# A third, narrow PSUM buffer and another order of products in the steps of a recurrent kernel

**Profiler page.** One profiled execution on the slowest core, in us unless ns is written; L12 is line 12 of the kernel. 1 busy time (PEld: TensorE's weight loads), 2 busy tenths in 40 slices (PEclk: granted clock), 3 DMA queues, 4 the chain that ended last, 5 costly groups with the idle time before them and its releaser, 6 DMA issues. The chain is left out here.

```text
span 3032.2 us, 38055 instructions
## 1 busy us (share of the span) xinstructions
PE 2696.3 (89%) x13672; PEld 1747.0 (58%) x13672; DVE 1636.5 (54%) x2390; ACT 986.8 (33%) x1811; POOL 1120.0 (37%) x879
## 2 busy tenths in 40 slices
PE   6889999999788799999999999877989989997877
PEld 4556666655455375666656766545656655664445
DVE  2668777877640433434434334215777777777622
ACT  2224333332222433524435334212323333332212
POOL 2766766667320000000000000015676757675300
PEclk9999999999899899999999999888999999998999
DMA  5566544444423200010000000044544444455224
GB/s 179 163 157 159 128 121 124 131 120 116 130 67 145 95 19 23 8 31 17 15 30 1 30 24 1 7 173 110 140 139 126 129 122 116 121 130 151 58 90 160
DMA packets 136939, 288.30 MB, mean 95 GB/s; under 512 B 11040, under 2 KB 54176, under 8 KB 135728
## 3 DMA queue, kind: packets, MB, share of 16 engines
q1 hardware_dynamic: 136752, 285.81, 33.1%
HBM read 241.76 MB, written 44.02 MB: 94 GB/s over the span
## 5 line engine op out<-in xcount | busy, mean ns | idle before, releaser
L1133 DVE TENSOR_TENSOR_SCAN r_ring<-V,r_ring 128x512 f32<-128x512 f32 x512 | 593.5, 1206 | 191.3 <-ACT V L891 179.1
L965 POOL TENSOR_TENSOR r_ring<-r_ring,r_kT 128x1020 f32<-128x1020 f32 x256 | 603.4, 2357 | 0.0
L979 POOL TENSOR_TENSOR r_ring<-r_ring,r_rT 128x1024 f32<-128x1024 f32 x96 | 226.1, 2355 | 204.5 <-DVE r_ring L1133 204.3
L1601 POOL TENSOR_TENSOR l_xnew<-l_xtok,l_b 128x512 f32<-128x512 f32 x16 | 19.9, 1266 | 707.5 <-DMA x_after<-l_xnew 665.0
L954 POOL TENSOR_TENSOR r_m<-r_m,r_ext 128x1024 f32<-128x1024 f32 x80 | 173.7, 2172 | 252.9 <-DVE r_m L1113 252.9
L1315 PE MATMUL D<-l_xnT,l_w 128*128 128x256 f32 x1024 | 240.4, 390 | 13.2 <-DVE l_hidden L1657 7.3
L1393 PE MATMUL D<-l_w,l_hidden 128*128 128x512 f32 x512 | 232.1, 598 | 0.8 <-DVE l_hidden L1657 0.8
L1315 PEld LDWEIGHTS D<-l_xnT,l_w 128*128 128x128 f32 x1024 | 193.0, 193 | 65.8 <-issue 25.4
L1528 ACT ACTIVATE l_probs<-l_probs,l_small 128x512 f32<-128x512 f32 x256 | 182.4, 713 | 120.8 <-DVE l_small L1634 118.7
L727 PE MATMUL O<-r_ring,red 128*32 128x256 f32 x2048 | 166.3, 399 | 52.3 <-POOL r_ring L979 31.3
L1138 DVE TENSOR_TENSOR r_ring<-r_ring,O 128x1024 f32<-128x1024 f32 x160 | 195.3, 1221 | 11.8 <-ACT O L901 6.4
(11 more groups left out here) (215 smaller groups left out, 4724.3 us busy)
## 6 DMA issues: line engine op xcount, KB each, us to landing
r_ring<-v_rows SPq DMA_DIRECT2D x256, 512.0 KB
x_after<-r_xr SPq DMA_DIRECT2D x16, 512.0 KB, 6.8
l_w<-in_l_w SPq DMA_DIRECT2D x2, 4096.0 KB, 25.1
v_rows<-r_vb SPq DMA_DIRECT2D x256, 31.9 KB
r_xin<-in_x SPq DMA_DIRECT2D x8, 512.0 KB, 9.1
r_gc<-in_ctxT SPq DMA_DIRECT2D x8, 512.0 KB, 11.2
r_xr<-in_x SPq DMA_DIRECT2D x8, 512.0 KB, 8.3
l_xtok<-x_after SPq DMA_DIRECT2D x8, 512.0 KB, 3.7
```

The source lines that it names most:

```text
L965: pool.tensor_tensor(kv[:, :, 1:T], kv[:, :, 1:T], kT[parity][:, c:c + 1, 0:T - 1].broadcast_to([P, 4, T - 1]), ALU.mult).then_inc(s["kv"], 1)
L979: pool.tensor_tensor(ring[g % RING][:, :, :], ring[g % RING][:, :, :], rT[st.parity][:, g // 4:g // 4 + 1, :].broadcast_to([P, 4, T]), ALU ...
L1133: dve.tensor_tensor_scan(half, wrep[:, :], half, 0.0, ALU.mult, ALU.add)\
```

**Old kernel.**

- median of 3 runs: 3048.25 us (3039.22 to 3056.0)
- profiled execution: 3034.01 us, span 3032.2 us
- granted TensorE clock, mean: 0.959 of full speed
- TensorE busy: 2696.3 us (89%)
- VectorE busy: 1636.5 us (54%)
- ScalarE busy: 986.8 us (33%)
- GpSimd busy: 1120.0 us (37%)
- VectorE scans (L1133), 512 of them: 1206 ns each
- VectorE multiplies by r (L1138), 160: 1221 ns each
- GpSimd multiplies by r (L979), 96: 2355 ns each

**Task.**

```python
def block(x, state, ...):                       # per batch, 256 tokens
    xa = ln(x)
    sx = shift(xa) - xa                         # token before, less this one
    xxx = tanh((xa + sx * maa_x) @ maa_w1)      # 5 fields of 32
    xk, xw, xv, xr, xg = xa + sx * (maa_stack + xxx[f] @ maa_w2[f])
    w = exp(-exp(time_decay + tanh(xw @ td_w1) @ td_w2))
    r, k, v, g = xr @ Wr.T, xk @ Wk.T, xv @ Wv.T, silu(xg @ Wg.T)
    for t in tokens:                            # 32 heads of 16 x 16
        a = k_t[:, None] * v_t[None, :]
        out_t = r_t @ (u * a + s)
        s = a + w_t[:, None] * s
    x1 = x + (groupnorm(out) * g) @ Wo.T
    xc = ln(x1); xk2, xr2 = mixes of xc and its shift
    return x1 + sigmoid(xr2 @ Wfr.T) * (square(relu(xk2 @ Wfk.T)) @ Wfv.T)
```

**Change tried.** Two jobs write only 256 columns, `A_PD1` (decay and gate, first product) and `F_W1`. They get the guest bank as a third, narrow buffer, and the other eighteen take `D0` and `D1` in turn. `A_XG` moves from TensorE's slot 12 to 10, `F_XT` from 13 to 12, `A_PR` from 12 to 13, `F_W1` from 15 to 14, ahead of `A_CF`. The statistics and the normalising of the coming input (`V_LN1`) move forward: VectorE from slot 10 to 6, GpSimd from 11 to 7, ScalarE from 13 to 10. GpSimd multiplies group 11 by r in place of group 9. Guest pieces of slot 14 go to 13 in the early and steady steps. TensorE gets waits that keep the guest pieces and the two narrow jobs apart in the shared bank. The centring of the v weights in the first step goes in four pieces instead of two.

```diff
-JOBS = (..., A_PD1, C_WO, A_PD2, A_PR, A_XG, F_XT, A_CF, F_W1)
+JOBS = (..., A_PD1, C_WO, A_XG, A_PD2, F_XT, A_PR, F_W1, A_CF)
-BUFFER = {A_XK: 0, G_PG: 1, D_XT: 0, ..., A_XR: 0, D_FV: 1,
-          A_PD1: 0, C_WO: 1, A_PD2: 0, A_PR: 1, A_XG: 0, F_XT: 1, A_CF: 0, F_W1: 1}
+NARROW = 2
+BUFFER = {A_PD1: NARROW, F_W1: NARROW, **{j: i % 2 for i, j in enumerate(j for j in JOBS if j not in (A_PD1, F_W1))}}
 PE_SLOTS = [[A_XK, G_PG], [D_XT, A_PK], [C_OT], [D_FR], [A_XV], [D_FK], [A_XW], [A_PV], [],
-            [A_XR, D_FV, A_PD1, C_WO], [], [A_PD2], [A_PR, A_XG], [F_XT, A_CF], [], [F_W1]]
-ACT_SLOTS = [[], [G_PG, D_XT], [V_SQUARE, A_PK, C_OT], [], [D_FR], [D_FK], [], [A_PV], [], [], [A_PD1], [A_PD2],
-             [A_PR, V_NORM2], [V_LN1], [F_XT], [F_W1]]
-DVE_SLOTS = [[A_XK], [G_PG, D_XT], [], [], [C_OT, A_XV], [], [A_XW], [], [], [A_XR, D_FV],
-             [V_LN1, C_WO, V_LN2], [], [], [A_PR, A_XG], [F_XT], [A_CF]]
-POOL_SLOTS = [[A_XK], [], [], [], [A_XV], [], [A_XW], [], [], [], [A_XR, V_LN2], [V_LN1], [], [A_XG], [], []]
+            [A_XR, D_FV, A_PD1, C_WO], [A_XG], [A_PD2], [F_XT], [A_PR], [F_W1, A_CF], []]
+ACT_SLOTS = [[], [G_PG, D_XT], [V_SQUARE, A_PK, C_OT], [], [D_FR], [D_FK], [], [A_PV], [], [], [V_LN1, A_PD1], [A_PD2],
+             [V_NORM2], [F_XT], [A_PR], [F_W1]]
+DVE_SLOTS = [[A_XK], [G_PG, D_XT], [], [], [C_OT, A_XV], [], [A_XW, V_LN1], [], [], [A_XR, D_FV],
+             [C_WO, A_XG, V_LN2], [], [], [F_XT], [A_PR], [A_CF]]
+POOL_SLOTS = [[A_XK], [], [], [], [A_XV], [], [A_XW], [V_LN1], [], [], [A_XR, V_LN2], [A_XG], [], [], [], []]
-R_ON_POOL = (2, 4, 8, 9, 13, 14)
+R_ON_POOL = (2, 4, 8, 11, 13, 14)
-GUEST_SLOTS = ({1: (2, 4, 6, 8, 12, 14), 2: (2, 8, 10, 14), ...
-               {0: (2, 4, 6, 8, 10, 14), 1: (2, 4, 6, 8, 10, 14), 2: (2, 8, 10, 14), ...
-PRODUCT_SLOTS = ({-1: (13, 14), 0: (2, 3, 5, 8, 10, 11)}, {})
+GUEST_SLOTS = ({1: (2, 4, 6, 8, 12, 13), 2: (2, 8, 10, 13), ...
+               {0: (2, 4, 6, 8, 10, 13), 1: (2, 4, 6, 8, 10, 13), 2: (2, 8, 10, 13), ...
+PRODUCT_SLOTS = ({-1: (12, 13), 0: (2, 3, 5, 8, 10, 11)}, {})
...
+        narrow = guest_bank[:, 0:T]
...
         def target(st, j):
             at = buffer(st.first_t, j)
-            return D[at], dcm[at]
+            return (narrow, None) if at == NARROW else (D[at], dcm[at])
...
                 def free(st, j):
...
+                    if j in (A_PD1, F_W1):
+                        slot = [j in x for x in PE_SLOTS].index(True)
+                        ahead = [p for p in pieces_here if (p.t, p.slot) < (st.first_t, slot)]
+                        if ahead or layer:
+                            earlier = ahead[-1].made + 1 if ahead else pieces_here[0].made
+                            pe.wait_ge(s["guest_read"], st.at(earlier, 8))
...
+                def after_narrow(st, slot):
+                    if in_step(st.first_t, F_W1) and slot >= 14:
+                        pe.wait_ge(s["tanh1"], up_to(st.n(-2), 8, 8))
+                    elif in_step(st.first_t - 1, F_W1):
+                        pe.wait_ge(s["tanh1"], up_to(st.n(-1), 8, 8))
+                    if in_step(st.first_t, A_PD1) and slot >= 9:
+                        pe.wait_ge(s["tanh_d"], up_to(st.n(-1), 4, 4))
...
                 def guest_piece(st, p):
+                    after_narrow(st, p.slot)
```

More of the change, by code:

```diff
@@ L30 @@
 NPAR = 11
-JOBS = (A_XK, G_PG, D_XT, A_PK, C_OT, D_FR, A_XV, D_FK, A_XW, A_PV, A_XR, D_FV, A_PD1, C_WO, A_PD2, A_PR,
-        A_XG, F_XT, A_CF, F_W1) = range(20)
+JOBS = (A_XK, G_PG, D_XT, A_PK, C_OT, D_FR, A_XV, D_FK, A_XW, A_PV, A_XR, D_FV, A_PD1, C_WO, A_XG, A_PD2,
+        F_XT, A_PR, F_W1, A_CF) = range(20)
 NJ = len(JOBS)
@@ L40 @@
 END_JOBS = (C_OT, D_FV, C_WO, E_XT, E_FK, E_FR, E_FV)
-BUFFER = {A_XK: 0, G_PG: 1, D_XT: 0, A_PK: 1, C_OT: 0, D_FR: 1, A_XV: 0, D_FK: 1, A_XW: 0, A_PV: 1, A_XR: 0, D_FV: 1,
-          A_PD1: 0, C_WO: 1, A_PD2: 0, A_PR: 1, A_XG: 0, F_XT: 1, A_CF: 0, F_W1: 1}
+NARROW = 2
+BUFFER = {A_PD1: NARROW, F_W1: NARROW, **{j: i % 2 for i, j in enumerate(j for j in JOBS if j not in (A_PD1, F_W1))}}
 LAST_BUFFER = {G_PG: 1, D_XT: 0, C_OT: 1, D_FR: 0, C_WO: 1, D_FK: 0, D_FV: 1, E_XT: 0, E_FK: 1, E_FR: 0}
@@ L87 @@
 FIRST_DECAY_AT = 13
-GUEST_SLOTS = ({1: (2, 4, 6, 8, 12, 14), 2: (2, 8, 10, 14), 6: (2, 8, 10, 14), 7: (1, 3, 5, 7, 9, 11, 13, 14), B: range(8)},
-               {0: (2, 4, 6, 8, 10, 14), 1: (2, 4, 6, 8, 10, 14), 2: (2, 8, 10, 14), 6: (2, 8, 10, 14),
+GUEST_SLOTS = ({1: (2, 4, 6, 8, 12, 13), 2: (2, 8, 10, 13), 6: (2, 8, 10, 14), 7: (1, 3, 5, 7, 9, 11, 13, 14), B: range(8)},
+               {0: (2, 4, 6, 8, 10, 13), 1: (2, 4, 6, 8, 10, 13), 2: (2, 8, 10, 13), 6: (2, 8, 10, 14),
                 7: (1, 3, 5, 8, 11, 14), B: range(4)})
-PRODUCT_SLOTS = ({-1: (13, 14), 0: (2, 3, 5, 8, 10, 11)}, {})
+PRODUCT_SLOTS = ({-1: (12, 13), 0: (2, 3, 5, 8, 10, 11)}, {})
 STREAMED = range(2, 7)
@@ L131, in order @@
     return {B - 1: LAST_JOBS, B: END_JOBS}.get(t, JOBS)
-FIRST_BUFFERS = {t: {j: i % 2 for i, j in enumerate(j for j in JOBS if in_step(t, j))} for t in (-1, 0, 1)}
+FIRST_BUFFERS = {t: {A_PD1: NARROW, F_W1: NARROW,
+                     **{j: i % 2 for i, j in enumerate(j for j in JOBS if in_step(t, j) and j not in (A_PD1, F_W1))}}
+                 for t in (-1, 0, 1)}
 def buffer(t, j):
@@ L329, in rwkv_layer @@
         wrep, guest_bank = k["V"]
+        narrow = guest_bank[:, 0:T]
         v_rows_of = [x[:, :].rearrange("p (o n) -> p o n", n=E) for x in (c0, c1)]
-        centred_out = [k["VV"][:, :].rearrange("p (i n) -> p i n", n=E), D[0][:, :, :]]
+        centred_out = [D[0][:, 0, :], D[0][:, 1, :], wrep, k["O"][0][:, :]]
         pieces_here = PIECES[layer]
@@ L622, in dense @@
                         for c in range(NC):
-                            m = pe.matmul(dt_[:, 0, 0:T], w1[:, c, 0:P], cm(xin[st.parity])[:, c, :],
+                            m = pe.matmul(dt_[:, :], w1[:, c, 0:P], cm(xin[st.parity])[:, c, :],
                                           start=(c == 0), stop=(c == NC - 1))
@@ L639, in dense @@
                                 rows = slice(DM * half, DM * half + DM)
-                                pe.matmul(dt_[rows, 0, 0:T], td1[:, c, rows], cm(mixed_in(st, 2))[:, c, :],
+                                pe.matmul(dt_[rows, :], td1[:, c, rows], cm(mixed_in(st, 2))[:, c, :],
                                           start=(c == 0), stop=(c == NC - 1))
-                            m = pe.matmul(dt_[of_gate, 0, 0:T], w1[:, c, P:P + DM], cm(xin[1 - st.parity])[:, c, :],
+                            m = pe.matmul(dt_[of_gate, :], w1[:, c, P:P + DM], cm(xin[1 - st.parity])[:, c, :],
                                           start=(c == 0), stop=(c == NC - 1))
@@ L658, in centre_v_weights @@
                     for i, dst in enumerate(centred_out):
[L659 to L663, removed]
+                        for o in range(NC):
+                            m = pe.matmul(dst[:, o * P:(o + 1) * P], v_rows_of[o // 2][:, o % 2, i * P:(i + 1) * P],
+                                          centre[:, :], start=True, stop=True)
                         m.then_inc(s["wv_made"], 1)
@@ L735, in body @@
                         pe.wait_ge(s["weights_a"], up_to(layer, 16 * 5, 16 * 5))
-                        pe.wait_ge(s["wv_centred"], up_to(layer, 2, 2))
+                        pe.wait_ge(s["wv_centred"], up_to(layer, NC, NC))
                     ended = iter(st.pieces())
@@ L820, in dense @@
                         if st.first_t == -2:
[L821 to L824, removed]
+                            for i in range(NC):
+                                act.wait_ge(s["wv_made"], up_to(layer, NC, i + 1))
+                                act.activation(wv[:, i, :], centred_out[i], ACT.Copy).then_inc(s["wv_centred"], 1)
                     elif j == F_W1:
@@ L827, in dense @@
                             for half in range(2):
-                                act.activation(th[DD * half:DD * half + DM, f, :], dt_[f * DM:(f + 1) * DM, 0, 0:T],
+                                act.activation(th[DD * half:DD * half + DM, f, :], dt_[f * DM:(f + 1) * DM, :],
                                                ACT.Tanh).then_inc(s["tanh1"], 1)
@@ L839, in dense @@
                         for half in range(2):
-                            act.activation(th[DD * half:DD * half + DD, 5, :], dt_[of_decay, 0, 0:T],
+                            act.activation(th[DD * half:DD * half + DD, 5, :], dt_[of_decay, :],
                                            ACT.Tanh).then_inc(s["tanh_d"], 1)
                         for half in range(2):
-                            act.activation(th[DD * half:DD * half + DM, 4, :], dt_[of_gate, 0, 0:T],
+                            act.activation(th[DD * half:DD * half + DM, 4, :], dt_[of_gate, :],
                                            ACT.Tanh).then_inc(s["tanh_d"], 1)
```

**Predicted.** TensorE was taken to set the pace, busy 93.9 of 100 us. Of 4.6 us a step, new waits of about 1.3 us and a few tenths left about 3, 36 us over some 12 steps: 3015 us, range 2985 to 3042.

**After the run.** Slower: a run takes 0.58% more time than it did.

The changed kernel takes 3063.19 us (median of 7 runs, 3060.16 to 3068.7) against 3046.62 us for the kernel before in the same comparison (7 runs, 3033.98 to 3056.0). The ratio is 1.0058, with a 95% interval of 1.0036 to 1.008. The profiled execution took 3068.7 us with a span of 3066.9 us, at a mean granted clock of 0.948 (0.959 before). TensorE's busy time rose from 2696.3 to 2707.1 us with the same 13672 matmuls.

The account below looks back on a forecast made before the run.

Parts of the forecast that it names:

- the move of GpSimd's multiply from group 9 to group 11: GpSimd's queue: puts 1.2 us ahead of VectorE's feed-forward work, takes the same from group 11; counted as nothing.
- The strongest way to a slower kernel: VectorE's last four groups: late deliveries make two new TensorE waits of about 3 us a step, about 3070 us; slower 0.08.
- three waits: TensorE, steady step: input 2.38 us, first tanh 1.53 us, output projection's buffer 0.72 us; all go, 4.6 us a step.
- a few tenths: TensorE, each step: new waiting for the guest bank that the narrow product now shares, a few tenths of a us.
- the step it had read: Recurrent layers, kernel before: a steady step of about 97 us, whose waits were taken for some 12 steps.
- the new wait for r times k: TensorE ahead of the correction product: VectorE makes r times k behind a scan and the mixed input; about 1.3 us.

**Why the prediction was wrong.**

The prediction was 3015 us, with slower given a chance of 0.08; the kernel took 3063.19 us, 0.58% more than before.

**The main cause.** The change gave GpSimd the multiply by r of group 11, and moved TensorE's r product (`A_PR`, 32 matmuls) from ahead of the sum of group 11 to behind it. In GpSimd's queue this multiply stands behind a multiply by k (2.35 us) and the addition for the gate input (2.17 us), and takes 2.35 us itself, so it ends 6.3 us after the scan that it needs. TensorE had nothing else ahead of that sum. It stood idle there for 6.35 us in the steady step that was looked at closely, and for 6.3 to 7.3 us in each of ten steps. With the multiply of group 11 put back on VectorE, and all the rest of the change kept, the kernel took 2976.5 us, 87 us less and 2.3% below the kernel before. It takes both moves: the swap of groups alone, in the kernel before, took 3051.1 us (ratio 1.0023), since there the 7.17 us r product covers GpSimd; and with GpSimd still on group 11 but the r product back ahead of the sum, the kernel took 2994.5 us. Nor is GpSimd overloaded: in that step it had stood idle for 11.43 us just before these pieces, until VectorE's statistics of the residual were there. So it is the place in the queue that made the multiply late.

**The step that failed.** The prediction counted the move of GpSimd's multiply from group 9 to group 11 as nothing, because the number of multiplies on each engine stays the same. It looked at load, and not at which queue ends last ahead of the sum. The durations stood in the trace of the kernel before (2.36, 2.17 and 2.36 us for GpSimd's three pieces, 7.17 us for the r product), and so did the moves in the diff: GpSimd's addition for the gate input came into slot 11, and the r product went from slot 12, ahead of the sum of group 11, to slot 13, behind it. Exchanging the two pieces on GpSimd, so that the multiply came ahead of the addition, took the wait from 6.35 to 4.22 us and the time to 3031.4 us.

**The strongest way to a slower kernel, as the prediction put it.** It was VectorE delivering the mixed input and r times k too late. The sign came true and the mechanism didn't: in a steady step of the changed kernel TensorE waited 0.3 us for r times k and not at all for the mixed input; with the multiply put back it waited 0.64 us for r times k.

**The gains that were forecast.** The prediction took 4.6 us a step off for three waits, gave 1.3 us and a few tenths back for new ones, and kept 3 us a step, 36 us in all. The three waits, for the normalised input (2.38 us), for the first tanh (1.53 us) and for the output projection's buffer (0.72 us), all went from the step it had read. But the amount was too small: with the multiply put back that step fell from 97.5 to 92.9 us, 4.6 us, and the kernel by 69 us. Between the traces of these two kernels ten steps fell by 2.3 to 6.6 us each, 48 us in all.

The step that was read isn't the usual one. Here are the waits of TensorE in another step of the kernel before, 342.6 to 439.5 us:

```profile
PE D L561 <- ACT r_xin L762: 2.4, 1, 2.4
PE D L585 <- DVE r_uv L1125: 1.4, 1, 1.4
PE D L623 <- DVE r_xin L1100: 1.2, 1, 1.2
PE D L568 <- DVE r_gT L1116: 1.0, 1, 1.0
PE D L576 <- DVE r_xr L1075: 0.7, 1, 0.7
PE O L727 <- POOL r_ring L979: 0.6, 1, 0.6
```

There is no wait for the tanh. In its place stand 1.2 us for the mixed input of the narrow product (`F_W1`) and 1.4 us for a buffer that VectorE reads out. The wait for the mixed input stands in seven of the ten steps and takes 22.4 us in 12 places over the whole span; the wait for the tanh ahead of the first mix takes 9.3 us in 5. The prediction counted the second and not the first, and with the multiply put back both are nearly gone (2.7 and 1.9 us). On the other side it sized the new wait for r times k (`r_m`, L661) at 1.3 us, and 0.64 us were measured in the step with the multiply put back; and it left out a new wait of 1.3 us for VectorE's multiply of group 11, which the r product no longer covers.

**The step added up.** From one r product to the next a step took 97.5 us before, 100.4 us after and 92.9 us with the multiply put back. Between the last two lie 7.5 us: the waits differ by 4.6 us (7.9 less 3.3), the r product by 2.4 us (9.59 in that step, less 7.17) and the sum ahead of it by 0.44 us (1.08 less 0.64). Between the first and the last lie 4.6 us: 2.8 us of waits (6.1 less 3.3) and 1.5 us in the correction product (3.51 less 1.97, in a step in which it was slow), which leaves 0.3 us. In the step of the list above nothing was slow: it fell from 96.97 to 92.85 us, and 3.96 of these 4.12 us are waits (7.33 less 3.37).

**What the runs showed of the clock.**

What I had not expected is that the products behind a wait can take up to twice as long. In the kernel before, TensorE waits 2.38 us for the normalised input in nine steps. In six of them the correction product (`A_CF`, 8 matmuls) behind the transposes then takes 1.89 us, in the other three 3.54, 3.51 and 2.58 us. Two steps that follow each other, first the 4 us up to the end of the wait, then the correction product (us, PE, PEld, DVE, ACT, POOL busy, granted clock, DMA share, GB/s):

```profile
2346.00:2350.00 4.00, 1.62 (x19) 0.94 (x16) 3.70 (x5) 3.16 (x5) 1.36 (x2) 1.00 0.39 136
2350.20:2353.70 3.50, 3.50 (x14) 2.42 (x16) 1.89 (x3) 2.96 (x6) 3.50 (x2) 0.53 0.25 69
```

```profile
2443.50:2447.50 4.00, 1.62 (x19) 0.96 (x16) 3.76 (x5) 3.15 (x5) 1.30 (x2) 1.00 0.51 129
2447.63:2449.52 1.89, 1.89 (x14) 1.40 (x16) 1.69 (x2) 1.69 (x4) 1.89 (x2) 1.00 0.52 132
```

Ahead of the product TensorE did 19 matmuls in both, and was busy for 1.62 of 4 us. These rows don't show what makes one slow. So the 3.51 us of the step that was read aren't the usual length, and what the change gains there differs from step to step.

The longer wait behaves otherwise. In the kernel after, the 6.3 us wait and the r product behind it; and the r product where only 1.32 us of waiting was ahead of it:

```profile
2455.60:2461.90 6.30, 0.00 (x0) 0.00 (x0) 4.57 (x5) 6.16 (x12) 6.30 (x4) 0.82 0.69 160
2462.95:2471.84 8.89, 8.89 (x38) 7.59 (x35) 5.59 (x9) 0.00 (x0) 8.89 (x7) 0.80 0.28 75
```

```profile
2396.86:2404.03 7.17, 7.17 (x38) 6.34 (x35) 7.10 (x8) 4.29 (x9) 7.17 (x6) 1.00 0.68 150
```

This 6.35 us wait costs about 2.2 us more in what follows (1.7 us in the product, 0.44 us in the sum). It does so every time: behind the thirteen waits of 2.9 to 7.3 us at this place the r product took 8.58 to 9.73 us. Behind the waits of 4.2 to 5.2 us that were left when GpSimd multiplied ahead of its addition, it took 8.34 to 9.75 us; the mean of ten steps is 9.03 us with either, so this price did not shrink with the wait. Behind the ten waits of 1.3 to 2.2 us that were left with the multiply put back on VectorE, it took 7.17 us.

A mean of 0.53 or 0.80 is a mix of the two levels, 1.2 and 2.4 GHz. The Trainium skill, page "TensorE: Matmul & The Clock Gate", section "What's actually happening", says that the gate sets the rate by how busy TensorE has been recently and knows half and full rate alone. The trace agrees on the two rates: the matmuls of the correction product start 427 ns apart where it takes 3.51 us and 216 ns apart where it takes 1.89 us.

GpSimd's multiply by r takes 2356 ns and VectorE's 1221 ns for the same 128x1024 elements, 1.93 times as long. The Trainium skill, page "GPSIMD Engine Reference", section "Engine selection", puts GpSimd at about twice VectorE's time for operations of two inputs; the trace agrees.

**What to carry to other kernels.**

When a piece of work is given to a slower engine, ask what stands ahead of it in that engine's queue and what its reader has left to do in the meantime; the counts of work per engine can stay the same while 6 us of wait appear. A long product right ahead of the wait can hide the lateness, so a change that moves the product and a change that moves the work have to be looked at together. And a wait on TensorE can cost more than itself: behind the 6.35 us wait the sum and the product took 2.2 us more at a lower granted clock, and behind a wait of 2.38 us this happened in three steps of nine. So read a term of a forecast in several steps before you multiply it by their number.
